# Scatters ahead of the root mean squares and ahead of the gathers in a fused graph layer and mixture of experts

## The edit

In `Plan`, iteration 31 has no `front` any more: the four tiles of its group are combined behind its blocks 119 to 122. In iteration 31 SyncE stages groups 27 and 28 before it stores the sums of group 30, and GpSimd issues all 16 scatters of these two groups before the eight gathers of group 16. In the other iterations with scatters and expert blocks, three half groups (12 scatters) are issued before the `rrms` power and one (4) behind it, where it was two (8) and two (8). The wait for a chunk's scatters moves into `load_rows`.

```diff
@@ Plan
-            if it < NG:
+            if it < NG - 1:
                 self.front[it], u = u[:2], u[2:]
@@ sync
             def load_rows(n):
+                if n < plan.chunks[plan.chunk_of[n]][2] + 2:
+                    chunk_rows(n)
...
+                if it == NG - 1:
+                    for g in plan.scatter[it]:
+                        stage_rows(g)
                 if 0 <= q < NG - 1:
                     store_sums()
...
                 for n in plan.rows_first(it):
-                    chunk_rows(n)
                     load_rows(n)
...
-                if it < NG:
+                if it < NG - 1:
                     for g in plan.at(plan.scatter, it):
                         stage_rows(g)
@@ gpsimd
-                for g, ts in (scatter_halves(q)[4 if burst(q) else 0:] if q < NG else []):
+                for g, ts in (scatter_halves(q)[4 if burst(q) else 0:] if q < NG - 1 else []):
                     scatter(g, ts)
                 halves = scatter_halves(it)
+                if it == NG - 1:
+                    for g, ts in halves:
+                        scatter(g, ts)
                 for g in plan.at(plan.combine, it):
                     gather(g)
...
+                if it == NG - 1:
+                    halves = []
                 if burst(it):
-                    for g, ts in halves[:2]:
+                    for g, ts in halves[:3]:
                         scatter(g, ts)
                 ... # rrms power
                 if burst(it):
-                    for g, ts in halves[2:4]:
+                    for g, ts in halves[3:4]:
                         scatter(g, ts)
```

## What the kernel has to compute

```python
h = einsum('bnm,bmd->bnd', adj, layernorm(x)) @ W1 + b1     # (128,128,1024)
x = x + silu(rmsnorm(h, rms_w)) @ W2 + b2
t = layernorm(x).reshape(16384, 256)
p, e = top_k(softmax(t @ router_w.T), 2);  p = p / p.sum(-1)
x = x + t + sum_k p[k] * (gelu(t @ w1[e[k]] + b1[e[k]]) @ w2[e[k]] + b2[e[k]])
```

## Baseline

| | |
|---|---|
| time, median of 3 | 1841.36 us (1836.25 to 1846.86) |
| profiled execution, its own time | 1843.46 us |
| its span | 1841.5 us |
| TensorE matmul busy | 1654.4 us (90%) |
| VectorE busy | 1170.4 us (64%) |
| ScalarE busy | 1099.9 us (60%) |
| GpSimd busy | 630.8 us (34%) |
| scatters (L682), 256 | 262.6 us busy |
| gathers (L696), 256 | 257.9 us busy |

### Profiler output for the unedited kernel

How to read it: one execution, slowest core, us unless ns; L and a number is a source line. 1 busy time by engine, 2 the same in 40 slices (tenths; PEclk the granted TensorE clock), 3 DMA queues, 4 the chain that set the end, 5 groups by cost and what they waited for, 6 DMA issues and landing times.

```text
span 1841.5 us, 33900 instructions
## 1 busy us (share of the span) xinstructions
PE 1654.4 (90%) x11691; PEld 1526.9 (83%) x11691; DVE 1170.4 (64%) x2599; ACT 1099.9 (60%) x1935; POOL 630.8 (34%) x627
## 2 busy tenths in 40 slices
PE   5999988988999999999999999999999998688880
PEld 4778877877999998999988899998899998678870
DVE  2665656654667756667866667775667775466573
ACT  2576556645776666776776576676676666444440
POOL 0110110362000445122266411137522237337665
PEclk8899999998999999999999999999999999899895
DMA  6164522343544547554665654556665457888995
GB/s 214 49 235 174 183 98 92 133 149 132 171 130 155 180 176 240 153 178 167 230 222 206 219 164 146 183 194 248 217 214 181 146 212 269 292 296 305 338 314 176
DMA packets 189672, 358.25 MB, mean 195 GB/s; under 512 B 20496, under 2 KB 98368, under 8 KB 189376
## 3 DMA queue, kind: packets, MB, share of 16 engines
q1 hardware_dynamic: 163536, 284.74, 46.0%
q0 software_dynamic: 24576, 67.14, 10.6%
q10 hardware_dynamic: 1392, 4.22, 0.7%
HBM read 329.15 MB, written 154.14 MB: 262 GB/s over the span
## 4 chain that ended last, share of the span: by engine, by line
PE 57%; DVE 12%; POOL 8%; issue 7%; DMA 7%; ACT 5%; SPq 2%; ACTq 0%; POOLq 0%; DVEq 0%
PE A L1347 7%; PE A L1349 7%; PE A L1348 7%; POOL xs L682 5%; PE F L1347 4%; PE O L1347 4%; PE F L1349 4%; PE F L1348 4%; PE O L1349 4%; PE O L1348 3%; DMA w_in<-w1d 3%; PE F L1357 3%; PE X L1504 2%; POOL late L696 2%; DMA late<-ys,slot 2%
## 5 line engine op out<-in xcount | busy, mean ns | idle before, releaser
L682 POOL DMA_INDIRECT xs<-late,slot x256 | 262.6, 1026 | 200.8 <-DMA late<-xn2d 101.3
L1347 PE MATMUL O<-room,act_hi 128*128 128x256 f32 x1024 | 303.0, 296 | 20.7 <-DVE act_lo L1175 20.7
L721 POOL TENSOR_TENSOR rrms<-ms,neg_half 128x4 f32<-128x4 f32 x32 | 36.5, 1140 | 805.1 <-DVE ms L1137 805.1
L696 POOL DMA_INDIRECT late<-ys,slot x256 | 257.9, 1007 | 126.5 <-issue 70.8
L1348 PE MATMUL O<-room,act_hi 128*128 128x256 f32 x1024 | 287.8, 281 | 0.0
L1349 PE MATMUL O<-room,act_lo 128*128 128x256 f32 x1024 | 287.7, 281 | 0.0
L1175 DVE TENSOR_TENSOR act_lo<-y,act_hi 128x512 fp32r<-128x512 f32 x256 | 176.6, 690 | 146.3 <-ACT act_hi L798 146.3
L900 ACT ACTIVATE gelu<-F,b_of 128x256 f32<-128x256 f32 x340 | 142.8, 471 | 200.8 <-PE F L1349 171.2
L792 ACT ACTIVATE y<-y,cols 128x512 f32<-128x512 f32 x256 | 183.1, 715 | 91.6 <-DVE y L1170 91.6
L1347 PE MATMUL F<-bT_hi,w_in 128*128 128x256 f32 x680 | 208.3, 306 | 32.6 <-DMA w_in<-w1d 31.0
L1170 DVE SCALAR_TENSOR_TENSOR y<-A,cols,rb 128x512 f32<-128x512 f32 x256 | 190.4, 747 | 68.2 <-PE A L1349 36.0
(11 more groups left out here) (174 smaller groups left out, 3975.7 us busy)
## 6 DMA issues: line engine op xcount, KB each, us to landing
w_in<-w1d SPq DMA_DIRECT2D x170, 512.0 KB
w_in<-w2d SPq DMA_DIRECT2D x132, 512.0 KB
xb<-xs SPq DMA_DIRECT2D x170, 256.0 KB, 3.2
ys<-late SPq DMA_DIRECT2D x170, 256.0 KB
b_in<-b2d SPq DMA_DIRECT2D x170, 128.0 KB
x_in<-in_x_dram SPq DMA_DIRECT2D x32, 512.0 KB, 7.4
xn2d<-xn SPq DMA_DIRECT2D x32, 512.0 KB, 4.0
x2d<-x SPq DMA_DIRECT2D x32, 512.0 KB
```

The source lines that it names most:

```text
L682: pool.indirect_dma_start(xs_dram[c % 2], bass.IndirectOffsetOnAxis(ap=slot[:, c % 3, t, k:k + 1], axis=0), xst[:, g % 3, b, :], None).the ...
L696: pool.indirect_dma_start(yg[:, u % 4, k, :], None, ys_dram[c % 3], bass.IndirectOffsetOnAxis(ap=slot[:, c % 3, (g - g0) * GB + b, k:k + 1 ...
L1347: pe.matmul(dst, hi, m_hi, start=start, stop=False, skip_group_check=True)
```

## A guess before measuring

The prediction took TensorE to bound the changed stretch, with small waits for gathers behind GpSimd's scatters. Its terms, 7 + 1 - 3, made 5 us less: 1836 us, between 1825 and 1848.

## On the chip

| | before | after |
|---|---|---|
| time, median of 4 | 1843.11 us | 1820.47 us (1816.25 to 1824.52) |
| span of the profiled execution | 1841.5 us | 1820.7 us |
| TensorE matmul busy | 1654.4 us | 1647.6 us |
| GpSimd busy | 630.8 us | 626.7 us |

The account below looks back on a forecast made before the run.

Parts of the forecast that it names:

- four scatters fit ahead of the power of the mean squares: GpSimd before the power: idle 5.96 and 6.63 us in the tightest scatter iterations, so four scatters (5.1 us) don't delay it.
- everything behind it comes 5.1 us earlier: GpSimd's queue behind the scatters: all of it moves 5.1 us earlier, more than TensorE's longest wait of 3.0 us.
- What the gathers are worth: TensorE's waits where rows are scattered: at most 15.5 us, about half of it from gathers and saved, 7 us.
- 7 + 1 - 3 us: Forecast sum: 7 us won on gather waits, 1 us won and 3 us lost in iteration 31; 5 us less.
- late gathers: Iteration 31: gathers behind 16 scatters begin near 1553, first tile near 1562, wanted near 1557; costs 2 to 4 us.
- iteration 31 brings little: Iteration 31: last output matmul free of gathers, about 1 us won, against 2 to 4 us lost on its later gathers.
- the strongest way to a slower time: Iteration 31: VectorE, stuck on gathers, holds TensorE up 8 us or more, earlier gathers give little: 1848 us; slower had 0.12.
- the wait for chunk 4's first rows stays: Chunk 4's load: its 9.0 us wait doesn't shrink, since SyncE reaches the load only after storing the block before.

## Looking back

### Why the prediction was too small

**That four scatters fit ahead of the power of the mean squares was right but for one iteration.** GpSimd's tightest idle time before it was 5.96 us, four scatters take 5.1, and 0.78 us was left. Only in iteration 20, which had become shorter itself, the power came late and TensorE waited 0.20 us.

**That everything behind it comes 5.1 us earlier was right, but only one of the things behind it was priced.** The prediction counted gathers alone. Behind the same scatters stood the power of the sums, for which VectorE waits at the start of the next graph layer, and TensorE for VectorE: 1.00, 1.82, 1.02 and 1.81 us, 5.7 us in four iterations. This term was put at nothing, without a reason, and it is the first step that failed. After the change these four waits are gone, and so are four for gathers, 12.1 us together. With the two powers ahead of the second 8 scatters, and nothing else changed, the kernel took 5.0 us less. With 12 scatters behind the power of the mean squares in place of 8, these four waits became 6.12, 6.88, 6.11 and 6.89 us and the kernel took 1872.9 us in place of 1842.3.

**What the gathers are worth is the second step that failed.** The prediction took half of TensorE's 15.5 us of waits for the low half of the activations, 7 us, and 1 us for iteration 31. As a sum of waits that was near: four came from gathers, 6.5 us with that of iteration 31. But with these alone taken away, by combining no tile at the end of the graph layer, the kernel took 12.5 us less. In its trace TensorE also waited 3.2 us less for the next group's low half, which VectorE makes behind the late combines, and was busy 6.3 us less with the same 6619 matmuls between the `rrms` powers of iterations 12 and 30. In the kernel after, two such waits (at 721.45 and 1026.86 before) shrank from 1.4 and 1.5 us to 1.0 and 0.5. In place of the forecast 7 + 1 - 3 us the runs gave 12.5 for the gathers, 5.0 for the power of the sums and nothing for the late gathers.

**That matmuls run slower where the clock falls was left out.** Over iterations 19 to 27 the kernel became 15.3 us shorter, 4.7 of them by matmuls that ran faster. Before, the clock fell behind the longest wait, 2.96 us at 1278.87 (start, length, busy time of each engine; granted clock, DMA share, GB/s):

```profile
1271.00:1276.00 5.00, 4.92 (x43) 4.72 (x42) 1.31 (x3) 1.73 (x3) 3.78 (x5) 1.00 1.02 397
1276.00:1281.00 5.00, 2.13 (x10) 2.13 (x11) 3.77 (x12) 1.08 (x2) 3.78 (x5) 0.69 0.58 226
1281.00:1286.00 5.00, 5.00 (x23) 4.70 (x23) 0.91 (x5) 3.35 (x5) 3.78 (x5) 0.62 0.26 104
1286.00:1291.00 5.00, 4.65 (x38) 4.30 (x37) 4.92 (x8) 2.08 (x4) 0.40 (x1) 1.00 0.27 80
```

In the third row TensorE is busy for all of its 5 us, and up to 1284.2 us its matmuls of 256 columns start every 0.21 us, in the first row every 0.12: at a granted clock of 0.62 over the row, part of it ran at 1.2 GHz and the rest at 2.4. After the change none of this stretch of iterations has a slow piece of the kind. The Trainium skill, in "TensorE: Matmul & The Clock Gate", section "HAM oscillation — how this bites in real kernels", describes a kernel whose waits for DMA pull the clock down, so that the work behind each wait starts cold. These traces agree for the waits of 2.96 us and of 1.81 us at 1311.29, where the clock was 0.71 from 1310 to 1315 us; behind the wait of 1.82 us at 1002.53 it stayed at 1.00, so not each wait costs that. Nor does each slow piece need a wait: with the split of 12 and 4 alone the clock was 0.66 from 1255 to 1260 us, behind 16 matmuls of 8 columns and no wait over 0.2 us.

**That iteration 31 brings little was right, but the loss in it was put too high.** The prediction put 1 us won against 3 us (2 to 4) lost on late gathers. They began 40.1 us behind the power of iteration 30, at 1550.5 us on the clock of the kernel before; forecast was 1553, though its own terms (1534.9, 20.4 more for 16 scatters, 5.1 less for the split) come to 1550. After the change TensorE waits 3.0 us there, but it waited 2.9 us at the same matmul before, for something else, and with the split of 12 and 4 the kernel took 1820.5 us both with and without the change of iteration 31. Alone, with the split left at 8 and 8, that change made VectorE wait for 7.9 us and the kernel 0.21% slower (0.02 to 0.40%). That was the strongest way to a slower time that the prediction named, and with the GpSimd queue 5.1 us earlier the same wait was 0.35 us.

**That the wait for chunk 4's first rows stays was right.** It went from 9.0 to 8.4 us although the scatters of that chunk ended 34 us earlier (1530.42 in place of 1564.61), of which 19 us is the whole kernel's being earlier. With the split alone they were issued up to 1545.24, and the wait was 8.4 us as well. SyncE issues the load at 1557.89, behind its store of a block's result at 1556.63.

**The main cause of the 22 us** is that GpSimd's queue behind the scatters was late in iterations 19 to 31, and TensorE stood, by way of VectorE, on two things in it. With the 12 and 4 split alone the kernel took 1820.5 us (ratio 0.9895). With both waits taken away in another way, the powers ahead of the second 8 scatters and no combine at the end of the graph layer, and no scatter moved, it took 1822.7 us (0.9880). The gathers' part alone gave 12.5 us (0.9932), the power's alone 5.0 us (0.9973); the 4.6 us between their sum and the 22.1 of both together are within what the intervals leave open. How much of the gathers' 12.5 us was slow clock stays open: its trace and that before are one execution each, the clock's slow pieces fell at other places in other runs, and no run changed the clock by itself.

### What to carry to other kernels

On an engine that works in program order, list everything that stands behind the work you move, and for each the engine that waits for it; price the shift at every such wait, not only at the one that the chain happened to show. A shift to later can be paid in full at the first of them and make the second vanish. Idle time ahead of a small urgent instruction is room for bulk work as long as the trace shows it in every iteration, here 5.96 us for 5.1 us of scatters; it shrinks when the iteration around it gets shorter, so look again after the change. And a short wait of TensorE can cost more than its length, so read the granted clock behind it before sizing its removal.

### What the hardware showed that was not expected

Indirect DMAs mostly keep GpSimd 0.97 us each (256 scatters: 1.03 on average) with 0.30 us between them, so that four more ahead of an instruction made each of four waits longer by 5.12, 5.06, 5.09 and 5.08 us: the delay went through VectorE to TensorE with nothing lost. The power of the sums that VectorE waited for at 1310.28 took 1.00 us on GpSimd (at 1309.25), as most of them do in the kernel after, where VectorE does not wait for them, and nothing in its own row tells of the wait that it caused. The Trainium skill, in "Perfetto Trace Analysis", section "Per-instruction lifecycle: what the profiler-reported window actually captures", says that the wait for a semaphore lies outside the time a profiler gives for an instruction. The trace agrees: the 2.01 us stands only in VectorE's idle time ahead of its next instruction.
